# A decoder layer on one core: turning all main cross-attention probabilities by memory and VectorE instead of half of them

## The diff under test

In tiles 1 to 27 all four main rounds go by memory. The stores and loads come in two parts, pairs 0 to 2 and pairs 3 to 7, and each part has its own semaphores. The first part's stores wait only for the first burst's scaling. VectorE transposes the first part right after the second `top` of the step, and the second part where both halves stood before. TensorE turns only the left-over keys of these tiles, and ScalarE copies only that round.

```diff
-    probs_dram = nc.dram_tensor("even_probs", (P, 4, 2 * P), F32, kind="Internal").ap()
-    moved = pt[:, 4:4 + H2 // 2, :].rearrange("p s t -> p (s t)")
+    probs_dram = nc.dram_tensor("main_probs", (PS, P, 2 * P), F32, kind="Internal").ap()
+    moved = pt[:, 4:4 + H2, :].rearrange("p s t -> p (s t)")
+    PARTS = ((0, 3), (3, PS))
...
             if crossing(n + 1):
-                cross(n + 1)
-
-        def cross(n):
-
-            need(sp, s["s_scaled"], NS * n)
-            sp.dma_start(probs_dram, prob[:, n % 2, 0:PS:2, 0:2 * P]).then_inc(s["p_stored"], 16)
-            need(sp, s["p_stored"], 16 * n)
-            need(sp, s["o_done"], n)
+                need(sp, s["s_scaled"], NS * n + 1)
+                store_probs(n + 1, 0)
+                need(sp, s["s_scaled"], NS * (n + 1))
+                store_probs(n + 1, 1)
+                need(sp, s["o_done"], n + 1)
+                load_blocks(n + 1, 0)
+                load_blocks(n + 1, 1)
+
+        def store_probs(n, part):
+
+            first, end = PARTS[part]
+            even, odd = first + first % 2, first + 1 - first % 2
+            sp.dma_start(probs_dram[even:end:2, :, :].rearrange("g p k -> p g k"), prob[:, n % 2, even:end:2, 0:2 * P]).then_inc(s[f"p_stored{part}"], 16)
+            o = 2 * (REM + 1)
+            sp.dma_start(probs_dram[odd:end:2, :, :].rearrange("g p k -> p g k"), prob[:, n % 2, odd:end:2, o:o + 2 * P]).then_inc(s[f"p_stored{part}"], 16)
+
+        def load_blocks(n, part):
+
+            first, end = PARTS[part]
+            need(sp, s[f"p_stored{part}"], 32 * n)
             for b in range(4):
-                sp.dma_start(moved[32 * b:32 * b + 32, :].rearrange("j (g a i) -> j g a i", g=4, a=4),
-                             probs_dram.rearrange("(a j) g (b i) -> b j g a i", a=4, b=4)[b])\
-                    .then_inc(s["p_moved"], 16)
+                sp.dma_start(moved[32 * b:32 * b + 32, 2 * P * first:2 * P * end]
+                             .rearrange("j (g i) -> j g i", i=64),
+                             probs_dram.rearrange("g (a j) (b i) -> b j (g a) i", a=4, b=4)[b, :, 4 * first:4 * end, :])\
+                    .then_inc(s[f"p_moved{part}"], 16)
...
-        def cross(n, u):
-
-            if u == 1:
-                need(dve, s["p_moved"], 64 * n)
-            for g in ((0, 1) if u == 1 else (2, 3)):
-                for h in range(2):
-                    o = 2 * P * g + h
-                    block = moved[:, o:o + 2 * P - 1:2]
-                    last = dve.transpose(block, block)
+        def cross(n, part):
+
+            first, end = PARTS[part]
+            need(dve, s[f"p_moved{part}"], 64 * n)
+            for h in range(2):
+                block = moved[:, 2 * P * first + h:2 * P * end + h - 1:2]
+                last = dve.transpose(block, block)
             last.then_inc(s["p_blocked"], 1)
...
             if tiled(n + 1):
                 top(n + 1, 1)
+            if crossing(n):
+                cross(n, 0)
             if turning:
                 xt_copy(i + 1, 1)
...
             if crossing(n):
-                if u in (1, 4):
+                if u:
                     return
```

More of the change, by code:

```diff
@@ L1480, in cross_attention @@
              "route_step route_exp counted counts_read routed scattered expert_high expert_low first_normed "
-             "first_turned first_high first_low numbered placed mine_normed mine_high mine_low p_stored p_moved p_blocked").split()
+             "first_turned first_high first_low numbered placed mine_normed mine_high mine_low p_stored0 p_stored1 p_moved0 "
+             "p_moved1 p_blocked").split()
     s = {n: sem("b_" + n) for n in names}
@@ L1500, in crossed, with turns, act_copies, dve_copies @@
         return min(max(n - 1, 0), NT - G - 1)
-    def rounds(n):
-        return 5 * n - 2 * crossed(n)
+    def turns(n):
+        return 5 * n - 4 * crossed(n)
+    def act_copies(n):
+        return 3 * n - 2 * crossed(n)
+    def dve_copies(n):
+        return 2 * (n - crossed(n))
     HERE = {0: 0, 1: 1, 2: 4, 3: 6}
@@ L1693, in pt_copy @@
                 need(act, s["o_done"], n)
[L1694 to L1699, removed]
+            if crossing(n) and u:
+                return
+            need(act, s["pt_turned"], turns(n) + u + 1)
+            act.activation(pt[:, 4 * u:4 * u + 4, :], pt_bank.rearrange("p (c t) -> p c t", c=4), ACT.Copy)\
                 .then_inc(s["pt_evac_act"], 1)
@@ L1928, in pt_copy @@
             if crossing(n):
-                if u == 4:
-                    cross(n, 1)
-                    cross(n, 4)
+                cross(n, u // 4)
                 return
-            need(dve, s["pt_turned"], rounds(n) + u + 1)
+            need(dve, s["pt_turned"], turns(n) + u + 1)
             dve.tensor_copy(pt[:, 4 * u:4 * u + 4, :], pt_bank.rearrange("p (c t) -> p c t", c=4))\
@@ L2298, in step @@
                 top(n + 1, 0)
-            if tiled(n):
+            if tiled(n) and not crossing(n):
                 pt_copy(n, 1)
@@ L2390, in turn_p @@
                 need(pe, s["s_scaled"], NS * n)
-            done = 2 * (n - crossed(n))
+            acts, dves = act_copies(n), dve_copies(n)
             if crossing(n):
-                if u in (1, 4):
+                if u:
                     return
-                if u == 0 and not crossing(n - 1):
-                    need(pe, s["pt_evac"], done)
-                need(pe, s["pt_evac_act"], 3 * n + (0, None, 1, 2)[u])
-            else:
-                evac, value = ((s["pt_evac_act"], 3 * n) if crossing(n - 1) else (s["pt_evac"], done),
-                               (s["pt_evac_act"], 3 * n + 1), (s["pt_evac"], done + 1),
-                               (s["pt_evac_act"], 3 * n + 2), (s["pt_evac_act"], 3 * n + 3))[u]
+                if not crossing(n - 1):
+                    need(pe, s["pt_evac"], dves)
+                need(pe, s["pt_evac_act"], acts)
+            else:
+                evac, value = ((s["pt_evac_act"], acts) if crossing(n - 1) else (s["pt_evac"], dves),
+                               (s["pt_evac_act"], acts + 1), (s["pt_evac"], dves + 1),
+                               (s["pt_evac_act"], acts + 2), (s["pt_evac_act"], acts + 3))[u]
                 need(pe, evac, value)
@@ L2406, in turn_p @@
                     src = flat[:, n % 2, o:o + P]
-                elif crossing(n):
-                    o = 2 * PAIR * (2 * (u - 2) + k // 2) + PAIR + 2 * (REM + 1) + k % 2
-                    src = flat[:, n % 2, o:o + 2 * P - 1:2]
                 else:
@@ L2436, in values @@
             b = n // (G * NB)
-            need(pe, s["pt_evac_act"], 3 * n + 1)
+            need(pe, s["pt_evac_act"], act_copies(n) + 1)
             need(pe, s["ot_low"], 2 * n)
@@ L2445, in values @@
                               start=g == 0, stop=False, skip_group_check=True)
-            need(pe, s["pt_evac_act"], 3 * n + 3)
             if crossing(n):
@@ L2449, in values @@
             else:
-                need(pe, s["pt_evac"], 2 * (n - crossed(n)) + 2)
+                need(pe, s["pt_evac_act"], act_copies(n) + 3)
+                need(pe, s["pt_evac"], dve_copies(n) + 2)
             for g in range(4):
@@ L2454, in values @@
                         head = 4 * g + 2 * half + h
[L2455 to L2460, removed]
+                        o = 2 * P * (head // 2) + h
+                        turned = moved[:, o:o + 2 * P - 1:2] if crossing(n) else pt[:, 4 + head, :]
                         last = pe.matmul(ot_bank[half][h * D2:(h + 1) * D2, g * P:(g + 1) * P],
@@ L2523, in count @@
                 bank = pt_bank
-                need(pe, s["pt_evac"], 2 * (NT - crossed(NT)))
+                need(pe, s["pt_evac"], dve_copies(NT))
                 need(pe, s["route_step"], BASE[r - 1] + READY + BATCHES[r - 1][1] + 1)
```

## The program it belongs to

```python
def _L0_xattn_ref(x, context, Wq, Wkv, null_kv, Wout, ln_scale, ln_bias):
    q = _split_heads(jnp.einsum('bnd,df->bnf', x, Wq))
    kv = jnp.einsum('bmc,cf->bmf', context, Wkv)
    k, v = jnp.split(kv, 2, axis=-1)
    ...
    k = jnp.concatenate((nk, k), axis=-2)
    v = jnp.concatenate((nv, v), axis=-2)
    sim = jnp.einsum('bhid,bhjd->bhij', q * scale, k)
    attn = jax.nn.softmax(sim, axis=-1)
    out = jnp.einsum('bhij,bhjd->bhid', attn, v)
    out = jnp.einsum('bnf,fd->bnd', out.transpose(0, 2, 1, 3).reshape(b, -1, INNER), Wout)
    ...
    return (out - mu) * jax.lax.rsqrt(var + EPS) * ln_scale + ln_bias
```

## The kernel as it stood

| what | value |
| --- | --- |
| time, median of 3 runs | 1281.37 us (1280.07 to 1284.33) |
| the profiled execution: time, span | 1280.47 us, 1278.8 us |
| PE busy over the span | 1249.4 us (98%), granted clock 0.998 |
| DVE busy over the span | 947.5 us (74%) |
| ACT busy over the span | 663.2 us (52%) |
| in 600 to 700 us: PE, DVE, ACT busy | 98.76, 81.69, 60.19 us |
| transposes of b_prob on PE (L2413) | 424, mean 286 ns, overlapped |
| copies of turned blocks on ACT (L1699) | 96, mean 607 ns |
| stores even_probs<-b_prob (L1594) | 27 of 512 KB, 3.3 us to landing |
| loads b_pt<-even_probs (L1598) | 108 of 128 KB, 3.3 us to landing |
| longest wait of PE between 300 and 900 us | 1.5 us; the ten largest causes sum to 10.2 us |

### Its profile

One profiled execution on the slowest core, in us unless ns is written; L12 is line 12 of the kernel. 1 busy time (PEld: TensorE's weight loads), 2 busy tenths in 40 slices (PEclk: granted clock), 3 DMA queues, 4 the chain that ended last, 5 costly groups with the idle time before them and its releaser, 6 DMA issues.

```text
span 1278.8 us, 31553 instructions
## 1 busy us (share of the span) xinstructions
PE 1249.4 (98%) x12132; PEld 1004.3 (79%) x12132; DVE 947.5 (74%) x2065; ACT 663.2 (52%) x1868; POOL 411.9 (32%) x477
## 2 busy tenths in 40 slices
PE   9999999999999999999999999999999999999998
PEld 8988677777777777887878877878788876788886
DVE  6649688887876777877878778787776886665563
ACT  4456333433333655656556465565655743755552
POOL 3213444444441112212131221312213232565353
PEclk9999999999999999999999999999999999999999
DMA  8542144444324222324233253341424114754620
GB/s 271 168 137 67 60 159 165 146 159 146 122 69 133 83 75 89 102 66 158 84 108 116 59 166 84 103 121 59 133 79 145 51 42 132 243 191 151 201 89 23
DMA packets 141540, 152.09 MB, mean 119 GB/s; under 512 B 69769, under 2 KB 92833, under 8 KB 141394
## 3 DMA queue, kind: packets, MB, share of 16 engines
q1 hardware_dynamic: 133074, 126.49, 31.7%
q0 software_dynamic: 8320, 23.62, 5.3%
HBM read 97.35 MB, written 56.23 MB: 120 GB/s over the span
## 4 chain that ended last, share of the span: by engine, by line
PE 81%; DVE 10%; ACT 5%; issue 2%; DMA 1%; POOL 0%; SPq 0%; DVEq 0%; POOLq 0%; ACTq 0%
PE bank L71 20%; PE bank L73 18%; PE bank L72 18%; PE bank L2429 6%; PE bank L2461 4%; PE bank L2413 3%; PE bank L2444 2%; ACT b_prob L1681 2%; PE bank L1306 2%; PE bank L1276 2%; DMA raw<-in_L_xattn_Wkv_dram 1%; PE bank L1250 1%; PE bank L2994 1%; DVE b_prob L1912 1%; PE bank L2512 1%
## 5 line engine op out<-in xcount | busy, mean ns | idle before, releaser
L1681 ACT ACTIVATE b_prob<-bank,b_neg_top 128x155 f32<-128x155 f32 x496 | 187.1, 408 | 119.6 <-DVE b_neg_top L1901 119.6
L71 PE MATMUL bank<-turned_h,big_h 128*128 128x512 f32 x320 | 131.2, 410 | 3.2 <-ACT wide L1688 2.0
L1901 DVE TENSOR_REDUCE b_neg_top<-bank 128x6 f32<-128x930 f32 (+1 forms) x93 | 92.1, 1014 | 55.0 <-PE bank L2429 55.0
L73 PE MATMUL bank<-turned_h,big_l 128*128 128x512 f32 x320 | 125.3, 392 | 0.0
L72 PE MATMUL bank<-turned_l,big_h 128*128 128x512 f32 x320 | 125.0, 391 | 0.0
L71 PE MATMUL bank<-b_wo_h,b_ot_h 128*128 128x512 f32 x256 | 112.4, 439 | 2.2 <-ACT b_ws L1718 2.0
L1681 ACT ACTIVATION_READ_ACCUMULATOR b_prob<-bank,b_neg_top 128x1 f32 x496 | 104.2, 210 | 0.0
L73 PE MATMUL bank<-b_wo_h,b_ot_l 128*128 128x512 f32 x256 | 101.6, 397 | 0.0
L72 PE MATMUL bank<-b_wo_l,b_ot_h 128*128 128x512 f32 x256 | 100.9, 394 | 0.0
L1912 DVE TENSOR_TENSOR b_prob<-b_prob,b_recip 128x930 f32<-128x930 f32 (+1 forms) x93 | 95.0, 1021 | 3.2
L1616 POOL TENSOR_TENSOR b_y_rstd<-b_var,minus_half 128x1 f32<-128x1 f32 x32 | 21.8, 682 | 206.9 <-DVE b_var L1891 206.7
(11 more groups left out here) (362 smaller groups left out, 3366.3 us busy)
## 6 DMA issues: line engine op xcount, KB each, us to landing
wide<-in_L_ffn_W_dram SPq DMA_DIRECT2D x16, 1024.0 KB, 5.4
even_probs<-b_prob SPq DMA_DIRECT2D x27, 512.0 KB, 3.3
b_pt<-even_probs SPq DMA_DIRECT2D x108, 128.0 KB, 3.3
slot_rows<-empty_row SPq DMA_DIRECT2D x8, 1032.0 KB, 5.5
a_xr<-in_x_dram SPq DMA_DIRECT2D x32, 256.0 KB, 2.9
x_scratch<-a_xr SPq DMA_DIRECT2D x32, 256.0 KB, 2.5
tiles<-x_scratch SPq DMA_DIRECT2D x32, 256.0 KB, 3.9
rows<-x_scratch SPq DMA_DIRECT2D x32, 256.0 KB, 3.8
```

The costliest lines, as they stand in the source:

```text
L71: pe.matmul(out, lh, rh, start=first, stop=False)
L73: return pe.matmul(out, ll, rh, start=False, stop=last)
L1681: last = act.activation(prob[:, n % 2, j, h:h + 2 * L2 - 1:2], burst_banks(n, b)[:, h, o:o + L2], ACT.Exp, bias=neg_top[:, n % 2, h, j:j + 1],
L1901: dve.tensor_reduce(neg_top[:, n % 2, :, first:end], burst_banks(n, b)[:, :, 0:(end - first) * L2].rearrange("p h (j k) -> p h j k", k=L2) ...
```

## On the chip

The kernel now needs 0.71% more time.

The changed kernel takes 1291.68 us (median of 6 runs, 1288.22 to 1297.09) against 1282.85 us for the kernel before in the same runs. The ratio is 1.0071, with a 95% interval of 1.0043 to 1.0099: it is slower by 0.7%.

The account below looks back on a forecast made before the run. The prediction took TensorE to bound the cross-attention; of 27 to 35 us saved over 27 tiles, some 60% of 27 us, 16 us, was left, giving 1265 us, range 1249 to 1281 us.

Parts of the forecast that it names:

- TensorE is the bound, and two rounds cost 1.0 to 1.3 us per tile: Cross-attention: TensorE, busy 98.76 of 100 us, sets the time; dropping two turning rounds saves 1.0 to 1.3 us per tile.
- The terms given: Per tile on TensorE: rounds of 0.38 and 0.50 us, 0.1 us slower product behind each, 0.3 us wait for ScalarE's copy.
- 27 to 35 us over 27 tiles, if nothing else comes up: Whole kernel: the per-tile saving on TensorE counted in all 27 tiles, 27 to 35 us before any loss.
- the forecast with the trip: Whole kernel: some 60% of 27 us, 16 us, stays as gain after the trip through memory gives part back.
- The first part's transposes fall where VectorE waits for exponentials anyway: VectorE's list: of about 2.4 us of transposes, 0.9 us falls where VectorE mostly waits for exponentials.
- the 2.4 us estimated: VectorE: four longer transposes take about 2.4 us, against 1.66 us for eight of 128 columns.
- The last part lands 2 us later, and VectorE stands at the second place, ahead of the projection's statistics: Last part's loads land about 2 us later; VectorE stands, 0.58 us idle covers little; gain lost in one step of four.
- Part is lost in the step that turns x: Step that turns x: first part's transposes stand ahead of the split TensorE needs, losing part of the gain; no separate size.
- the 11 us that I let go: Whole kernel: the part of the 27 us gain expected to be lost, as some 60%, 16 us, was left.
- The strongest way to slower: the round trip sets every step, 0.4 us longer, 1292 us: Scaling, store, load, transpose, scaling loop sets every step, each about 0.4 us longer: 1292 us; slower had chance 0.15.

## Review

### Why the prediction was wrong

The main cause of the loss is the place of the first part's transposes (head pairs 0 to 2) in VectorE's list. They stand early in the step, where their loads have mostly not landed, and everything behind them in that list waits too. In the changed kernel VectorE stood 32.9 us for the loads. With these transposes moved later in its list, directly ahead of those of the second part (pairs 3 to 7), and nothing else of the work changed, the kernel took 1270.29 us instead of 1291.68 us, and the waits for loads fell to 0.9 us. Moving them only in the step that turns x, one step in four, gave 1275.41 us, about three quarters of that: there TensorE turns the next group's input x and needs VectorE's splits of it, which stand behind the transposes, and its step had grown from 19.0 to 21.8 us and more.

The remaining quarter is read from the trace and was not tried by itself. In the step that routes rows, the fourth of a group, VectorE waited 1.71 us for loads ahead of the routing (timeline of VectorE, the changed kernel):

```profile
577.61 1.04 DVE L1942 STREAM_TRANSPOSE b_pt<-b_pt 128x384 f32<-128x384 f32 x2 [1.71 <-DMA b_pt<-main_probs]
```

The rows' scatter on GpSimd began 3.2 us later than before (581.50 instead of 578.26 us), and VectorE's norm and last scaling stood 1.52 us for GpSimd behind it. The next group's row loads waited for that scatter, and the next step's first stores stood behind these row loads, so the wait in this step helped to make the loads late in the step that turns x.

The Trainium skill, "PSUM — Partial Sum Buffer", section "Engine vs sequencer instructions", says that VectorE's queue is strictly first in, first out. The trace agrees: with the second split of x put ahead of the transposes TensorE's wait for it vanished (though waits for the later splits took its place, and the kernel took 1296.82 us), and with this split behind them TensorE waited 16.0 us for it in five steps.

- **TensorE is the bound, and two rounds cost 1.0 to 1.3 us per tile.** Right where TensorE stays the bound: the second step of a group fell from 22.48 to 21.40 us. The terms given (0.38 and 0.50 us, 0.1 us behind each round, 0.3 us) add up to 1.4 us, above that range and above what any step showed.
- **27 to 35 us over 27 tiles, if nothing else comes up.** Too large. With the stores and loads left out and the transposes kept, so that no data was ever late, the kernel still took 1265.95 us, a gain of 16 us, some 0.6 us per tile: the second step of a group gained 1.10 us, the third and fourth 0.66 and 0.78 us, and the one that turns x nothing, as TensorE only came earlier to a wait of 1.2 us for the last split of x. The time of a round taken out of a busy engine counts only in steps where that engine ends last; I multiplied by all 27 tiles. That 16 us is also the forecast with the trip is luck: the forecast put its loss on the trip, and this gain had no trip.
- **The first part's transposes fall where VectorE waits for exponentials anyway.** This step failed: it gave the landing of the first part's loads no time of its own. The idle time was there (1.26 us in the step that turns x), but not the data: VectorE waited 3.08 us for it in such a step of the changed kernel. (The transposes themselves took 2.6 us a tile, near the 2.4 us estimated.) An early store is not an early load. The first part's loads stand behind the second part's stores in the sync engine's list, and in one step of four the first part's stores themselves stood behind the row loads. Issuing these stores ahead of the row loads gave only some 5 us back (1286.88 us).
- **The last part lands 2 us later, and VectorE stands at the second place, ahead of the projection's statistics.** Wrong place. Between 500 and 930 us all waits for loads but one of 0.50 us stood ahead of the first part's transposes. At that place, where the second part's transposes stand, the trip was in time even with nothing awaited ahead of it: with all transposes there, VectorE waited 0.9 us in all between 430 and 1000 us.
- **Part is lost in the step that turns x.** The right step and the right mechanism, but far too small: it was taken for a part of the 11 us that I let go, and these steps grew from about 19.0 us to between 21.8 and 23.7 us in the four of them between 590 and 863 us. TensorE's clock fell behind most of these waits too: products started 0.43 us apart instead of 0.23 us for some 3 us behind a wait of 2.65 us, and the granted clock was 0.50 in the 3 us behind waits of 3.43 and 3.42 us, though it stayed at 1.00 behind one of 2.91 us.
- **The strongest way to slower: the round trip sets every step, 0.4 us longer, 1292 us.** The time agrees with 1291.68 us, the mechanism does not: the second and third step of a group became shorter (22.48 to 21.40 and 19.61 to 19.34 us), and the same trip, waited for later in VectorE's list, cost 0.9 us of waits.

The clock's two levels in these waits are those that the Trainium skill, "TensorE: Matmul & The Clock Gate", section "What's actually happening", gives: 1.2 and 2.4 GHz. The trace agrees: 0.43 us against 0.23 us between products.

### What to carry to other kernels

When work is moved to an engine with an in-order list, ask for each wait you insert when its data lands, and what stands behind it that another engine needs; a transfer that cost 0.9 us of waits at one place of the list cost the kernel 21 us more at another. The time of an early load counts from the transfer queue's own order, so read what is ahead of it there before you plan to use it early. And count the gain of relieving the busiest engine only in those steps where that engine ends last.

### What the runs showed of the hardware

With the first part's transposes moved later in all steps, one scaling on VectorE took 2.88 us in the fourth step where the same operation takes 1.13 us elsewhere. GpSimd's addition to the rows ran inside it (timelines of VectorE and of GpSimd):

```profile
666.33 2.88 DVE L1934 TENSOR_TENSOR b_prob<-b_prob,b_recip 128x930 f32<-128x930 f32 x1
666.95 1.26 POOL L1645 TENSOR_TENSOR rows<-rows,lnb_b 128x512 f32<-128x512 f32 x1
```

A small GpSimd operation behind that took 1.44 us instead of 0.54 us. The long scaling came in all five fourth steps between 580 and 910 us, with 2.87 to 2.89 us. In the kernel before and in the changed one, where the operations fell otherwise, this scaling took at most 1.19 us between 500 and 930 us. The Trainium skill, "SBUF — State Buffer", section "SBUF: two separate sides", says that a VectorE operation with two inputs in SBUF and a GpSimd operation that reads SBUF shut each other out of a shared pair of ports. The rows fit that in part: VectorE's operation ended 1.0 us behind GpSimd's addition, as if it had waited for it, though by the record it began first. It wasn't tried by itself. It is probably a part of why the fourth step kept 19.91 us there, against 18.63 us with the trip left out, where no scaling took that long.
